# Constants made on the chip, two row tiles of a top layer split into high and low parts, and a last layer in two PSUM banks

### What is the reference?

```python
e = stack([tbl_f[ids[:, f]] for f in range(8)], axis=1)       # 512 x 8 x 1024, float32
t = tanh(relu(x_not @ Wn1 + bn1) @ Wn2 + bn2)                 # fields 2 and 3, put back into iv
def pair_fuse(pairs, W1, b1, W2, b2):
    v = concatenate([iv[:, pairs[:, 0]], iv[:, pairs[:, 1]]], axis=-1)
    return relu(v @ W1 + b1) @ W2 + b2                        # W1 2048 x 1024, W2 1024 x 1024
z = (pair_fuse(and_pairs, Wa1, ...).sum(1) + pair_fuse(or_pairs, Wo1, ...).sum(1)
     + (iv * remaining).sum(1)) / count                       # 512 x 1024
h = concatenate([z, dense_ctx], axis=1)
h = maximum(h @ W_top1 + b_top1, 0)                           # 1040 x 512: T1
h = maximum(h @ W_top2 + b_top2, 0)                           # 512 x 256: T2
y = h @ W_top3                                                # 256 x 1
```

### What does the change do?

The identity (128x128) and the half sum (two 64x64 identities, one above the other) are made on the chip: GpSimd sets a tile to ones and clears it off the diagonal, and VectorE adds two halves of the result. The other constants (field numbers, the last layer's weights and T2's bias) ride in the integers' transfer, which moves from the sync engine's queue to ScalarE's; the constants' transfer is gone. Some of VectorE's register loads come later. T1's first four row tiles (two units) are split into high and low weights, and z's first half into high and low rows, 64 of each in one stationary tile; four products of 64 columns turn the resulting rows and add the halves up. T2's two column tiles go to separate banks, and each has its own semaphore step.

```diff
-SPLIT = [u for u in range(N_UNIT) if UNITS[u][0] not in ("t1", "t2")]
+SPLIT = [u for u in range(N_UNIT) if UNITS[u][0] != "t2" and UNITS[u][:2] not in (("t1", 4), ("t1", 6), ("t1", 7))]
...
-I_COLS = I_MINE + 1
-C_IDENT, C_SUM = 0, P
-C_FIELD_NO = C_SUM + R
-C_SECOND = C_FIELD_NO + NF
-C_W3 = C_SECOND + 1
-C_B2 = C_W3 + D2 // P
-C_COLS = C_B2 + D2 // P
+I_FIELD_NO = I_MINE + 1
+I_SECOND = I_FIELD_NO + NF
+I_INTS = I_SECOND + 1
+
+I_W3 = I_INTS
+I_B2 = I_W3 + D2 // P
+I_COLS = I_B2 + D2 // P
+C_IDENT, C_SUM, C_COLS = 0, P, P + R
 
 WARM_UP = 36
 
 
...
+        rows_h1 = place("rows_h1", [P, D1], F32, at_rows[1])
...
+        z_split = place("z_split", [P, KH, 2, R], F32R, at_st)
+        z = place("z", [P, KH, R], F32, at_st + 2 * KT * 2 * R * 4)
...
 
         ident = con[:, C_IDENT:C_IDENT + P]
         half_sum = con[:, C_SUM:C_SUM + R]
...
         n0, n1 = ints_f[:, I_FIELD:I_FIELD + 1], ints_f[:, I_FIELD + 1:I_FIELD + 2]
 
         def sem(name):
             return ctx.enter_context(nc.semaphore(name))
 
-        ints_in, consts_in, top_in = sem("ints_in"), sem("consts_in"), sem("top_in")
...
-            sp.dma_start(ints_i[:], ints).then_inc(ints_in, 16)
             at = 0
             for u in range(N_UNIT):
...
         def _(pool):
+            pool.memset(con[:], 1.0).then_inc(ones_set, 1)
+            pool.wait_ge(ones_set, 1)
+            pool.affine_select(out=ident, in_=ident, pattern=[[-1, P]], compare_op=ALU.is_equal, fill=0.0, base=0,
+                               channel_multiplier=1).then_inc(ident_set, 1)
             pool.wait_ge(idx_set, 1)
             for g in range(NG):
...
-            pe.wait_ge(consts_in, 16)
+            pe.wait_ge(ident_set, 1)
             busy(WARM_UP)
+            pe.wait_ge(sum_set, 1)
 
...
                 hi_pass(u, z_ps[part], both_of(or2, k0))
                 lo_pass(u, z_ps[part], both_of(or2, k0), u in U_Z).then_inc(unit_used, 1)
 
-            def t1_unit(u):
-                _, k0, tiles, _, _ = UNITS[u]
+            def t1_rows(u):
+                _, k0, _, _, _ = UNITS[u]
+                if k0 == 0:
+                    pe.wait_ge(z_hi, 1)
+                    pe.wait_ge(z_lo, 1)
+                pe.wait_ge(hi_set, split_no(u) + 1)
+                for i in range(2):
+                    at = HI_AT[u] + i * D1
+                    pe.matmul(h1_rows_ps, z_split[:, k0 + i].rearrange("p j b -> p (j b)"), w_hi[:, at:at + D1], start=k0 + i == 0, stop=False)
+                pe.wait_ge(lo_set, split_no(u) + 1)
+                for i in range(2):
+                    at = RAW_AT[u] + i * D1
+                    ins = pe.matmul(h1_rows_ps, z_split[:, k0 + i].rearrange("p j b -> p (j b)"), w_lo[:, at:at + D1], start=False, stop=k0 + i == KH - 1)
+                ins.then_inc(unit_used, 1)
+
+            def h1_transposes():
+                pe.wait_ge(h1_rows, 1)
+                for f in range(D1 // P):
+                    pe.matmul(h1_ps[f], rows_h1[:, f * P:(f + 1) * P], half_sum, start=False, stop=False)
+
+            def t1_tile(u, k):
                 pe.wait_ge(raw_in[u % IN_FLIGHT], 16 * (u // IN_FLIGHT + 1))
-                for k in range(k0, k0 + tiles):
-                    for f in range(D1 // P):
-                        at = (k - k0) * D1 + f * P
-                        ins = pe.matmul(h1_ps[f], w_raw[:, RAW_AT[u] + at:RAW_AT[u] + at + P], z[:, k, :], start=False, stop=k == KT - 1 and f % 2 == 1)
-                        if k == KT - 1 and f == 1:
-                            ins.then_inc(h1_done, 1)
+                for f in range(D1 // P):
+                    at = RAW_AT[u] + (k - UNITS[u][1]) * D1 + f * P
+                    ins = pe.matmul(h1_ps[f], w_raw[:, at:at + P], z[:, k - KH, :], start=False, stop=k == KT - 1 and f % 2 == 1)
+                    if k == KT - 1 and f == 1:
+                        ins.then_inc(h1_done, 1)
                 return ins
 
...
             o2_unit(U_Z[1])
+            t1_rows(U_T1)
+            z_transposes(1)
+            t1_rows(U_T1 + 1)
+            o2_unit(U_Z[2] - 2)
+            o2_unit(U_Z[2] - 1)
+            h1_transposes()
+            o2_unit(U_Z[2])
             pe.wait_ge(z_set, 1)
-            t1_unit(U_T1).then_inc(unit_used, 1)
-            t1_unit(U_T1 + 1).then_inc(unit_used, 1)
-            z_transposes(1)
-            for u in range(U_T1 + 2, U_Z[2] + 1):
-                o2_unit(u)
+            t1_tile(U_Z[2] + 1, 4)
+            z_transposes(2)
+            t1_tile(U_Z[2] + 1, 5).then_inc(unit_used, 1)
             pe.wait_ge(z_set, 2)
-            t1_unit(U_Z[2] + 1).then_inc(unit_used, 1)
-            z_transposes(2)
-            pe.wait_ge(z_set, 3)
-            t1_unit(U_T2 - 2).then_inc(unit_used, 1)
-            t1_unit(U_T2 - 1).then_inc(h1_done, 1)
-
-            for u in (U_T2, U_T2 + 1):
-                pe.wait_ge(raw_in[u % IN_FLIGHT], 16 * (u // IN_FLIGHT + 1))
-                pe.wait_ge(h1_set, u - U_T2 + 1)
-                for i in range(2):
-                    for f in range(D2 // P):
-                        at = RAW_AT[u] + i * D2 + f * P
-                        ins = pe.matmul(h2_ps[f], w_raw[:, at:at + P], h1[:, 2 * (u - U_T2) + i, :],
-                                        start=u == U_T2 and i == 0 and f == 0, stop=u == N_UNIT - 1 and i == 1 and f == D2 // P - 1)
-            ins.then_inc(h2_done, 1)
+            t1_tile(U_T2 - 2, 6).then_inc(unit_used, 1)
+            t1_tile(U_T2 - 1, 7).then_inc(h1_done, 1)
+
+            def t2_product(k, f):
+                u = U_T2 + k // 2
+                at = RAW_AT[u] + k % 2 * D2 + f * P
+                return pe.matmul(h2_ps[f], w_raw[:, at:at + P], h1[:, k, :], start=k == 0, stop=k == D1 // P - 1)
+
+            pe.wait_ge(raw_in[U_T2 % IN_FLIGHT], 16 * (U_T2 // IN_FLIGHT + 1))
+            pe.wait_ge(h1_set, 1)
+            t2_product(0, 0)
+            t2_product(1, 0)
+            t2_product(0, 1)
+            pe.wait_ge(raw_in[(U_T2 + 1) % IN_FLIGHT], 16 * ((U_T2 + 1) // IN_FLIGHT + 1))
+            pe.wait_ge(h1_set, 2)
+            t2_product(2, 0)
+            t2_product(3, 0).then_inc(h2_done, 1)
+            t2_product(1, 1)
+            t2_product(2, 1)
+            t2_product(3, 1).then_inc(h2_done, 1)
             for f in range(D2 // P):
                 pe.wait_ge(h2_set, f + 1)
-                ins = pe.matmul(y_ps, con[:, C_W3 + f:C_W3 + f + 1], h2[:, f, :], start=f == 0, stop=f == D2 // P - 1)
+                ins = pe.matmul(y_ps, w3[:, f:f + 1], h2[:, f, :], start=f == 0, stop=f == D2 // P - 1)
             ins.then_inc(y_done, 1)
 
         @block.scalar
         def _(act):
-            act.dma_start(con[:], consts).then_inc(consts_in, 16)
+            act.dma_start(ints_i[:], ints).then_inc(ints_in, 16)
             act.dma_start(extras_raw[:], extras).then_inc(extras_in, 16)
...
                 act.wait_ge(or_tp, h + 1)
                 act.activation(or2[:, halved(h), HI, :], sums[0][h], ACT.Relu).then_inc(or_hi, 1)
                 weights_hi(U_A2 + 5 + h)
-            for u in range(U_O2 + 1, U_T1):
+            for u in range(U_O2 + 1, U_T1 + 1):
+                weights_hi(u)
+            act.wait_ge(z_tp, 1)
+            act.copy(z_split[:, :, HI, :], z_tps[0]).then_inc(z_hi, 1)
+            for u in range(U_T1 + 1, U_Z[2] + 1):
                 weights_hi(u)
 
             def z_copy(part):
                 k0, tiles = Z_PARTS[part]
                 act.wait_ge(z_tp, part + 1)
-                act.copy(z[:, k0:k0 + tiles, :], z_tps[part]).then_inc(z_set, 1)
-
-            z_copy(0)
-            for u in range(U_T1 + 2, U_Z[2] + 1):
-                weights_hi(u)
+                act.copy(z[:, k0 - KH:k0 - KH + tiles, :], z_tps[part]).then_inc(z_set, 1)
+
+            act.wait_ge(unit_used, U_T1 + 2)
+            act.copy(rows_h1[:], h1_rows_ps).then_inc(h1_rows, 1)
             z_copy(1)
             z_copy(2)
             for h in range(2):
                 act.wait_ge(h1_done, h + 1)
                 act.activation(h1[:, 2 * h:2 * h + 2, :], tps[1][:, h * KH, :].rearrange("p (f b) -> p f b", f=2),
                                ACT.Relu).then_inc(h1_set, 1)
-            act.wait_ge(h2_done, 1)
             for f in range(D2 // P):
-                act.activation(h2[:, f, :], h2_ps[f], ACT.Relu, bias=con[:, C_B2 + f:C_B2 + f + 1]).then_inc(h2_set, 1)
+                act.wait_ge(h2_done, f + 1)
+                act.activation(h2[:, f, :], h2_ps[f], ACT.Relu, bias=b2[:, f:f + 1]).then_inc(h2_set, 1)
             act.wait_ge(y_done, 1)
             act.copy(y_row[:], y_ps).then_inc(y_set, 1)
             act.wait_ge(y_set, 1)
...
+            link(dve.tensor_copy(ints_f[:], ints_i[:, 0:I_INTS]))
 
...
 
...
 
-            field = [dve.value_load(ints_i[0:1, I_FIELD + j:I_FIELD + j + 1], min_val=0, max_val=NF - 1) for j in range(2)]
-            dve.wait_ge(entry_set, 1)
```

(60 more changed lines are left out.)

### Where does the old version spend its time?

One profiled execution on the slowest core, in us unless ns is written; L12 is line 12 of the kernel. 1 busy time (PEld: TensorE's weight loads), 2 busy tenths in 40 slices (PEclk: granted clock), 3 DMA queues, 4 the chain that ended last, 5 costly groups with the idle time before them and its releaser, 6 DMA issues.

```text
span 130.0 us, 1633 instructions; the slowest of 8 cores (128.1 to 130.0 us)
## 1 busy us (share of the span) xinstructions
PE 115.0 (88%) x587; PEld 94.2 (72%) x587; DVE 94.5 (73%) x100; ACT 82.5 (63%) x86; POOL 4.3 (3%) x8
## 2 busy tenths in 40 slices
PE   0796369999999992999999999999989998999893
PEld 0794257788877870778888868867867984799891
DVE  0820975799798896789999879976779997917100
ACT  3073836964987679959967797765579686316012
POOL 0660000000000000000000000000000000000000
PEclk9999955599999999779999999999999999999998
DMA  6799999999999999999999999999999999994000
GB/s 75 177 294 302 319 330 348 330 340 358 343 345 345 353 330 338 343 353 343 345 338 345 338 352 343 328 310 323 342 336 339 331 342 332 306 340 178 30 0 0
DMA packets 7538, 38.56 MB, mean 297 GB/s; under 512 B 975, under 2 KB 1103, under 8 KB 4204
## 3 DMA queue, kind: packets, MB, share of 16 engines
q1 hardware_dynamic: 6786, 36.23, 83.3%
q0 software_dynamic: 576, 2.10, 5.3%
q10 hardware_dynamic: 170, 0.16, 0.4%
HBM read 38.48 MB, written 0.00 MB: 296 GB/s over the span
## 4 chain that ended last, share of the span: by engine, by line
PE 50%; DMA 39%; ACT 4%; issue 2%; DVE 1%; POOLq 1%; POOL 1%; ACTq 0%
DMA w_raw<-stream 29%; PE acc L291 22%; PE acc L298 14%; DMA e_rows<-table,e_idx 9%; PE tps L436 6%; ACT w_hi L489 2%; PE tps L306 2%; PE acc L302 2%; DMA ints_i<-ints 2%; PE acc L471 2%; PE tps L445 1%; PE tps L311 1%; POOL e_rows L273 1%; POOLq L118 1%; DVE w_lo L623 1%
## 5 line engine op out<-in xcount | busy, mean ns | idle before, releaser
L623 DVE TENSOR_TENSOR w_lo<-w_raw,w_hi 128x2048 fp32r<-128x2048 f32 (+2 forms) x39 | 73.7, 1906 | 13.4 <-ACT w_hi L489 13.0
L489 ACT CAST w_hi<-w_raw 128x2048 fp32r<-128x2048 f32 (+2 forms) x39 | 62.0, 1600 | 19.7 <-DMA w_raw<-stream 17.1
L298 PE MATMUL acc<-w_lo,or 128*128 128x512 f32 (+1 forms) x56 | 14.2, 367 | 0.7 <-DVE w_lo L623 0.7
L291 PE MATMUL acc<-w_hi,or 128*128 128x512 f32 (+1 forms) x56 | 14.6, 373 | 0.0
L298 PEld LDWEIGHTS acc<-w_lo,or 128*128 128x128 f32 x56 | 9.6, 188 | 3.4 <-DVE w_lo L623 1.9
L291 PE MATMUL acc<-w_hi,and_first 128*128 128x512 f32 x32 | 9.4, 430 | 2.6 <-ACT and_first L497 2.6
L291 PEld LDWEIGHTS acc<-w_hi,or 128*128 128x128 f32 x56 | 9.3, 189 | 2.1 <-issue 0.9
L316 PE MATMUL tps<-con 128*128 128x128 f32 x36 | 6.7, 375 | 4.0 <-DMA con<-consts 4.0
L306 PE MATMUL tps<-con,e_rows 128*128 128x128 f32 x32 | 6.1, 354 | 4.4 <-DMA e_rows<-table,e_idx 4.4
L291 PEld LDWEIGHTS acc<-w_hi,and_first 128*128 128x128 f32 x32 | 6.6, 211 | 4.5 <-ACT and_first L497 3.1
L316 PEld LDWEIGHTS tps<-con 128*128 128x128 f32 x36 | 6.5, 203 | 4.0 <-DMA con<-consts 4.0
(11 more groups left out here) (106 smaller groups left out, 126.7 us busy)
## 6 DMA issues: line engine op xcount, KB each, us to landing
w_raw<-stream SPq DMA_DIRECT2D x26, 1024.0 KB, 16.4
w_raw<-stream SPq DMA_DIRECT2D x14, 512.0 KB, 17.8
w_raw<-stream SPq DMA_DIRECT2D x6, 256.0 KB, 16.0
con<-consts ACTq DMA_DIRECT2D x1, 102.5 KB, 3.2
e_rows<-table,e_idx POOLq DMA_INDIRECT x4, 9.4
extras_raw<-extras ACTq DMA_DIRECT2D x1, 48.5 KB
top_sb<-top SPq DMA_DIRECT2D x1, 38.2 KB
ints_i<-ints SPq DMA_DIRECT2D x1, 8.5 KB, 2.2
```

The costliest lines, as they stand in the source:

```text
L291: ins = pe.matmul(dst, x_of(i), w_hi[:, HI_AT[u] + i * n:HI_AT[u] + (i + 1) * n], start=False, stop=stop and i == tiles - 1)
L298: ins = pe.matmul(dst, x_of(i), w_lo[:, RAW_AT[u] + i * n:RAW_AT[u] + (i + 1) * n], start=False, stop=stop and i == tiles - 1)
L489: act.copy(w_hi[:, HI_AT[u]:HI_AT[u] + n], w_raw[:, RAW_AT[u]:RAW_AT[u] + n]).then_inc(hi_set, 1)
L623: dve.tensor_tensor(w_lo[:, RAW_AT[u]:RAW_AT[u] + n], w_raw[:, RAW_AT[u]:RAW_AT[u] + n], w_hi[:, HI_AT[u]:HI_AT[u] + n].bitcast(F32), ALU. ...
```

### How long did it take before?

| what | before |
|---|---|
| median of three runs | 132.63 us (132.18 to 132.96) |
| the profiled execution, its time | 131.97 us |
| its span on the slowest core (core 5) | 130.0 us (128.1 to 130.0 over the cores) |
| busy: TensorE, VectorE, ScalarE, GpSimd | 115.0, 94.5, 82.5, 4.3 us |
| read from HBM | 38.48 MB |
| constants' transfer | 102.5 KB, 3.2 us from issue to landing |
| integers' transfer | 8.5 KB, 2.2 us |
| weights, 1 MB units, from issue to landing | 16.4 us (median) |
| TensorE idle ahead of the last T1 products, for the copy of z | 0.35 us |
| TensorE idle ahead of the last layer's products, for h2 | 0.40 us |
| VectorE idle, 7.4 to 12.7 us, while it loads values into registers | 5.31 us |

### Did it help?

Change in run time: +3.0%.

The changed kernel took 136.19 to 137.31 us, against 132.49 us (median, 131.87 to 133.25) for the kernel before. The ratio of the two is 1.0303, 95% interval 1.0244 to 1.0362: about 4.0 us slower, where 132.0 us was forecast. In three more runs of it a pair of cores had a lower granted clock and took some 8 us longer (143.16 to 143.65 us), as happens to any of these kernels now and then; times, means and ratios in what follows leave such runs out.

What follows compares the result with a forecast made beforehand. The prediction took the stream of weights to bound the kernel: 0.6 us gained at the start, an even tail, so 132.63 - 0.6 = 132.0 us, between 130.9 and 133.3 in 8 cases of 10.

Steps and rivals of the forecast that it cites:

- The sync engine's queue loses an issue, so the stream begins 0.4 us sooner: Kernel start: the integers' issue leaves the sync engine's queue, so the stream can begin about 0.4 us sooner.
- The way to end slower: Start: integers beside the stream land 1 us or more later, gathers and waiting stream units shift, turn uncovered: 133.3 us.
- 102.5 KB of constants less, 0.3 us: Start: the 102.5 KB of constants are no longer moved, saving 0.3 us at 340 GB/s.
- The shift of the stream's first issue reaches the end in full: Start to end: sooner stream and dropped constants shorten the stream-bound path; 0.6 us of the 0.7 counted.
- The stream bounds the kernel up to the last O2 units: Main stretch: weights at 300 to 350 GB/s until near 118 us set the pace; TensorE sets the end only behind the low parts.
- The tail comes out even: Tail: the turn adds 0.6 us; against it, hiding z's copy (0.35 us) and part of h2's activation (about 0.25 us).

### Why was the prediction wrong?

The main cause of the 4.0 us is the move of the integers' transfer from the sync engine's queue, ahead of the stream of weights, to ScalarE's, beside it. With that one line changed in the kernel before, the time rose by 3.8% (interval 2.8 to 4.7), as much as the whole change's 3.0% (2.4 to 3.6) within the noise; with that one line put back in the changed kernel it was 0.9966 of the time before (0.9926 to 1.0007).

Point by point:

- *The sync engine's queue loses an issue, so the stream begins 0.4 us sooner: a gain of 0.4 us.* This step failed: the sum took the gain of the move and put its price, later integers, at nothing. The stream was indeed issued at 0.81 us and not at 1.17. But the integers then shared the DMA engines with the stream's first megabyte and landed 7.2 us after issue, not 2.2. The four gathers need them; the second and third units of weights wait for the first two gathers, and the third was issued at 17.4 us instead of 13.4; so the engines ran dry (3 GB/s from 7 to 10 us, 292 before). By 14 us 1.37 MB less had moved, 4.0 us at 340 GB/s. The same line that was to bring 0.4 us cost ten times as much.
- *The way to end slower: the integers land 1 us or more later, 133.3 us.* The mechanism was the right one and it was named; its size was off, 5.0 us for 1, and it was left out of the sum. The constants, which shared the start with the stream in the kernel before, had landed after 3.2 us, and 1 us was taken from that. That row was the wrong yardstick: they had been issued 0.42 us ahead of the stream. The other transfer of ScalarE's queue, the extras, was the row to go by (it stands below these points). It was issued 0.02 us behind the stream and landed at 6.96 us, 5.8 us after issue: 3.6 us more than the integers' 2.2, not 1. On the other cores ScalarE could start on the extras between 4.18 and 6.58 us, so that row too gives a spread and no single figure.
- *102.5 KB of constants less, 0.3 us.* Not seen. The kernel with the constants made on the chip, the integers in front of the stream and the old tail had a ratio of 1.001 (0.998 to 1.004): at most 0.3 us gained.
- *The shift of the stream's first issue reaches the end in full.* Not settled. With one line added to the changed kernel, so that the stream waits for the integers and its first unit is issued at 2.50 us, 1.3 us later than before, the ratio was 1.0008 (0.9958 to 1.0057). But that kernel also had the new tail; beside the same kernel with the integers in front (0.9966) it is 0.4% or 0.6 us slower, and the noise allows anything from nothing to all of the 1.3 us.
- *The stream bounds the kernel up to the last O2 units.* Right for what mattered, and the reason why the loss at the start came out whole at the end: the DMA engines were busy without a gap from 14 us on in both kernels, and the stream ended about 4 us later. Its end was read too early, though: in the kernel before the stream did not end near 118 us but ran down from 246 GB/s at 117 us to nothing at 122.
- *The tail comes out even.* Nearly so. From the last low part to the end of the output row's copy the changed kernel took 8.38 us on average of its cores and the kernel before 8.68. The wait for z's copy (0.35 us) is gone; T2's two banks let ScalarE work on h2's first half during the last products, and the wait for h2 fell from 0.40 to 0.20 us; the turn of the rows took 0.84 us of the path and not 0.6. The split products and the turn together took 3.0 us of TensorE's time where the plain products took 3.5, so 0.5 us less work and not 0.9. What the forecast passed over, the casts and low parts of T1's two units on ScalarE and VectorE, filled their waits: ScalarE's wait ahead of the last O2 casts fell from 2.68 to 0.18 us. With the integers in front in both, the kernel with the new tail took 132.57 us on average and the one with the old tail 133.20, beside each other on one chip; two times and one on another chip don't show this gain.

The constants and the extras in the kernel before, on its slowest core:

```profile
0.75 0.41 ACTq L481 DMA_DIRECT2D con<-consts  x1
...
1.19 0.67 ACTq L482 DMA_DIRECT2D extras_raw<-extras  x1
...
6.96 1.04 ACT L503 CAST ex_hi<-extras_raw 12x1024 fp32r<-12x1024 f32 x1 [3.79 <-DMA extras_raw<-extras]
```

The Trainium skill, DMA: Bandwidth & Descriptors, section Issuing engines are not separate DMA queues, tells of the sharing: transfers from the scalar, sync and gpsimd engines "run on the same 16 DMA engines and interleave with each other, regardless of the engine that started them". The trace agrees: the integers took 7.2 us beside the first unit of weights, 1.7 us on the same queue alone.

The Trainium skill, DMA: Bandwidth & Descriptors, section Queues, rings and completion order, adds two rules: a DMA engine takes turns between its queues by packets, and the write that raises a transfer's semaphore is strongly ordered, so it lands only after the earlier writes of that engine, those of other queues among them. By that rule the integers would be reported only once the weights written ahead of them have landed. This fits the changed kernel: nearly all of the stream's first unit was through before 7 us, and the integers and the extras were reported at 8.04 and 8.20 us. But it doesn't mean a wait for the whole unit: in the kernel before, the extras, issued 0.02 us behind the stream, were there between 4.18 and 6.96 us, and the first unit only between 7.75 and 9.06 us. Whether the integers' own bytes came late, or only the report of them, no run here tells apart.

### What carries over to other kernels?

A small transfer on which the first address computation hangs belongs in front of the bulk, as here on the bulk's own queue, or the bulk is held until it has landed; a second queue gave it no lane of its own here. When a transfer is moved, price it by a row of a transfer that was issued together with or behind the bulk, not by one that had a head start of 0.4 us. And follow the whole chain of waits behind it: here the bulk itself waited for what the late transfer started, so 5 us of lateness became 4 us of work that the DMA engines were behind, and this kernel, whose stream kept them busy from then on, didn't win them back.

### What did the runs show of the hardware that wasn't expected?

- A head start of 0.4 us made the difference. Integers issued 0.43 us ahead of a 1 MB transfer on the same queue landed after 2.4 us (15.0 KB) and 2.2 us (8.5 KB); issued in the same moment on another queue they took 7.2 us (15.0 KB) and 7.8 us (8.5 KB); alone on that other queue 1.7 us (15.0 KB). The bytes hardly matter. It is the order rather than the queue, as far as other transfers show it: the constants (102.5 KB) on the other queue, 0.42 us ahead of the stream, landed after 2.2 to 3.2 us over the cores, and the extras (48.5 KB) on it, 0.42 us ahead, after 2.1 to 2.4 us; 0.02 us behind the stream the extras took 3.0 to 5.8 us. The integers themselves were not run with a head start on the other queue.
- The last gather, issued at 13.08 us just ahead of the stream's next units (issued from 14.04 us), took 13.0 us to land, although it brings only 0.5 MB; before, issued at 7.97 us while the stream was held (its next unit came at 11.1 us), it took 11.2 us. Over the cores the slowest gather took 11.7 to 14.1 us, and 8.1 to 11.2 us before.
- The earlier warm-up ended at 8.0 us and TensorE then waited 6.1 us for rows; its granted clock was 0.50 from 14 to 29 us, the lower of its two levels (1.2 GHz), where it had been 0.66 on average on the slowest core before. With the integers in front again it was 0.81 in the same stretch on the slowest core. Over the cores the three are 0.50 to 0.61, 0.55 to 1.00 and 0.51 to 0.94.
